# A five-stage layer on one core: the second half's delta-rule pieces laid anew over tiles 0 to 7 of the third attention, and the image products spread behind tiles 0 to 5 of the first

**Profile.** The page is one execution under the profiler, slowest core; times in us unless marked ns, Lnnn a source line. Parts: engine busy times, 40 slices in busy tenths (PEclk is TensorE's granted clock), DMA queues, the critical chain, the costliest instruction groups (busy, mean ns, idle before and its releaser), DMA issues.

```text
span 683.6 us, 18663 instructions
## 1 busy us (share of the span) xinstructions
PE 431.1 (63%) x8198; PEld 333.0 (49%) x8198; DVE 412.1 (60%) x960; ACT 271.3 (40%) x646; POOL 129.7 (19%) x120
## 2 busy tenths in 40 slices
PE   5788776967612657876856732687768774308960
PEld 2665443645310435666745632476657663206740
DVE  0378696899999315337777858446475645603545
ACT  2444447433424436463432451446354452003420
POOL 3112011010000011111101201012112333460560
PEclk9989899985755769997986967679899996557995
DMA  9911000000000000000000000330000000012216
GB/s 301 276 42 34 2 1 2 3 4 4 2 1 0 1 3 1 2 3 2 4 1 2 4 1 0 119 128 3 1 2 10 10 13 20 28 52 49 59 37 187
DMA packets 24073, 24.23 MB, mean 35 GB/s; under 512 B 3920, under 2 KB 20112, under 8 KB 23672
## 3 DMA queue, kind: packets, MB, share of 16 engines
q1 hardware_dynamic: 22200, 19.66, 9.9%
q0 software_dynamic: 1792, 3.38, 1.5%
HBM read 14.71 MB, written 8.32 MB: 34 GB/s over the span
## 4 chain that ended last, share of the span: by engine, by line
PE 37%; DVE 29%; issue 15%; ACT 9%; POOL 5%; DMA 4%; SPq 1%; POOLq 0%; DVEq 0%; ACTq 0%
PE PS L673 6%; PE PS L717 4%; ACT AR L971 3%; POOL xscr L415 3%; PE PS L620 3%; PE PS L527 3%; DVE AR L1205 3%; PE PS L709 2%; PE PS L807 2%; DVE AR L1149 2%; DVE AR L1296 2%; DMA W<-w 2%; DVE AR L1203 2%; PE PS L814 2%; DVE AR L1256 2%
## 5 line engine op out<-in xcount | busy, mean ns | idle before, releaser
L673 PE MATMUL PS<-XT,W 128*128 128x128 f32 x512 | 83.6, 330 | 18.9 <-ACT AR L971 13.8
L673 PEld LDWEIGHTS PS<-XT,W 128*128 128x128 f32 x512 | 77.8, 238 | 25.3 <-ACT AR L971 16.9
L971 ACT ACTIVATE AR<-PS,W 128x128 f32<-128x128 f32 x256 | 69.5, 369 | 32.9 <-PE PS L673 32.7
L394 POOL TENSOR_TENSOR AR<-AR,SM 128x544 f32<-128x544 f32 x16 | 18.6, 1160 | 263.3 <-DVE SM L1307 263.3
L1295 DVE COPY AR<-ak 64x32 f32<-64x32 f32 x32 | 6.1, 191 | 78.0 <-ACT AR L971 70.7
L401 POOL TENSOR_TENSOR AR<-AR,Cn 128x1024 f32<-128x1024 f32 x16 | 30.8, 1922 | 72.3 <-DVE AR L1323 72.3
L620 PE MATMUL PS<-AR 32*32 32x32 f32 x2048 | 23.9, 205 | 28.6 <-issue 28.1
L1078 ACT ACTIVATE AR<-PS,W 128x308 f32<-128x308 f32 x32 | 16.6, 517 | 63.2 <-PE PS L807 63.2
L717 PE MATMUL PS<-AR,W 128*128 128x128 f32 x256 | 40.3, 322 | 0.0
L374 POOL TENSOR_TENSOR AR<-AR,SM 128x528 f32<-128x528 f32 x16 | 17.1, 1070 | 115.6 <-DVE SM L1105 115.6
L620 PEld LDWEIGHTS PS<-AR 32*32 32x32 f32 x2048 | 21.9, 116 | 33.3 <-issue 33.2
(11 more groups left out here) (242 smaller groups left out, 1011.2 us busy)
## 6 DMA issues: line engine op xcount, KB each, us to landing
AR<-fc SPq DMA_DIRECT2D x2, 2048.0 KB, 11.0
W<-w SPq DMA_DIRECT2D x1, 3702.5 KB, 15.1
yscr<-AR SPq DMA_DIRECT2D x8, 256.0 KB, 5.0
AR<-yscr SPq DMA_DIRECT2D x8, 256.0 KB, 4.0
xscr<-AR SPq DMA_DIRECT2D x1, 1225.5 KB, 17.1
Cn<-cst SPq DMA_DIRECT2D x1, 1066.5 KB, 7.9
AR<-xscr SPq DMA_DIRECT2D x16, 64.5 KB
XT<-xT SPq DMA_DIRECT2D x4, 256.0 KB, 9.2
```

The costliest lines, as they stand in the source:

```text
L673: ins = mm(PS[:, c // 4, (c % 4) * P:(c % 4 + 1) * P], wt(name, c * P, (c + 1) * P), x, start=True, stop=True)
L971: ins = A(dst[:, c, :], PS[:, c // 4, (c % 4) * P:(c % 4 + 1) * P], ACT.Identity, bias=wt(bias, c, c + 1))
```

**Starting point.**

- median of 3 runs: 684.95 us (679.07 to 689.96)
- profiled execution, its own time: 685.39 us
- its span: 683.6 us
- granted TensorE clock, mean: 0.791
- PE busy: 431.1 us (63%)
- DVE busy: 412.1 us (60%)
- ACT busy: 271.3 us (40%)
- POOL busy: 129.7 us (19%)

**Task.**

```python
a = cond(x, image)                      # 16 heads of 8, causal, image key and value in front
x = x + delta(a)                        # silu(conv(q, k, v)); per 32-row chunk:
#   A = inverse of (I + strict lower part of beta k k^T), solved row by row
#   u = A (beta v); o = (q k^T kept lower) u
#   branches = fir_short(v), fir_long(v), o, v
#   w = softmax(gate + alpha * (mean + std + max of each branch) / 3)
#   delta = rmsnorm(sum of w * branch) @ o_proj
y = cond2(x, image)                     # keys: image, the row before, the row, the row after
out = x + ffn(y)                        # router, top 2, capacity, gelu experts, weighted sum
```

**Patch.** In the first attention the image products, all behind tile 0 before (their outputs behind tiles 1 and 3), are cut in six and stand behind tiles 0 to 5. The first two chunks' query and key projections both come ahead of tile 0, and the other two at tiles 6 and 8.

In the third attention the second half's pieces move. TensorE: the short filter joins the readings in tile 2, and the long filter, the solve and the read-out each come a tile earlier (3, 4, 5). VectorE: the turning of the gram matrix moves into tile 0, the system into the end of tile 1, the row-by-row inverse into tiles 2 to 4, the statistics of the delta branch into tiles 5 and 6, its logits to the end of tile 6, and half of the mixing into tile 7. ScalarE: the gelus stand before the last silus, and the steps of the tail (square, root, exponential of the gate) are split; the root stands between the query and the key evictions of tile 7, the exponential behind the key evictions. The weighing of tile 7 is done ahead of the output projection, not within tile 8. `system` and `delta_stats` are cut into parts that compute the same.

```diff
...
@@ -466,30 +466,32 @@
             mm(bank(4, 1, 2 * NB), wt("cproj"), wt("bv1"), start=True, stop=True).then_inc(s_img, 1)
             q_proj(0)
             k_proj(0)
-            def image_projected():
+            q_proj(1)
+            k_proj(1)
+            def image_projected(r):
                 pe.wait_ge(s_vie, 1)
-                for t in range(T):
+                pe.wait_ge(s_qsw, 2)
+                pe.wait_ge(s_ksw, 8)
+                for t in range(8 * r, 8 * r + 8):
                     if t % 4 == 0 and t >= 8:
                         pe.wait_ge(s_z1, t // 4 - 1)
                     ins = mm(PS[0:64, 6 + (t // 4) % 2, (t % 4) * P:(t % 4 + 1) * P], vie[:, J * t:J * t + J, :], wt("cproj"), start=True, stop=True)
                     if t % 4 == 3:
                         ins.then_inc(s_z1p, 1)
-            def image_values():
+            def image_values(i):
                 pe.wait_ge(s_wb, 16)
                 pe.wait_ge(s_z1, 4)
-                for i, name in enumerate(("wk3", "wv3")):
-                    for c in range(C3):
-                        ins = mm(bank(6 + i, NB, NB * c), wt(name, c * P, (c + 1) * P), wt("condT"), start=True, stop=True)
+                for c in range(C3):
+                    ins = mm(bank(6 + i, NB, NB * c), wt(("wk3", "wv3")[i], c * P, (c + 1) * P), wt("condT"), start=True, stop=True)
                 ins.then_inc(s_ak, 1)
             def image_output(r):
                 pe.wait_ge(s_ak3, 2)
                 if r:
-                    pe.wait_ge(s_qsw, 2)
-                    pe.wait_ge(s_ksw, 8)
+                    pe.wait_ge(s_z2s, 1)
                 for i in range(8):
                     h = 8 * r + i
                     o = 64 * (h % 2)
@@ -559,16 +561,15 @@
             def tile1(t, pieces=()):
                 if t < T:
-                    if t in (2, 5, 8):
-
-                        n = (t + 1) // 3
-                        if n < 3:
-                            pe.wait_ge(s_z2s, n)
+                    if t in (6, 8):
+
+                        if t == 6:
+                            pe.wait_ge(s_z2s, 2)
                         else:
                             pe.wait_ge(s_qsw, 3)
                             pe.wait_ge(s_ksw, 12)
-                        q_proj(n)
-                        k_proj(n)
+                        q_proj(t // 2 - 1)
+                        k_proj(t // 2 - 1)
                 if 3 <= t < T + 3:
                     project(t - 3)
                 if t < T:
@@ -731,7 +732,7 @@
                         pe.wait_ge(c_ts, 2 * t)
                     proj3(t, "wq3", c_q)
                     proj3(t, "wk3", c_k)
-                if t >= 1:
+                if t >= 1 and t != TH:
                     image3(t - 1)
                     weigh3(t - 1)
                 if t < T:
@@ -749,20 +750,19 @@
                      15: (short,), 16: (long,)}
             for t in range(T + 3):
                 tile1(t, FIRST.get(t, ()))
-                if t == 0:
-                    image_projected()
-                    image_values()
-                if t in (1, 3):
-                    image_output(t // 2)
+                if t < 6:
+                    (image_projected, image_values, image_output)[t // 2](t % 2)
             proj(1, *HEAD[1])
             solved(0)
             read_out(0)
             out_proj(0)
             pe.wait_ge(s_z2, 16)
             pe.wait_ge(b_hc, 6)
-            SECOND = {0: (lambda h: gates(h, 0, 1, 2, 3), gram), 1: (sums,), 2: (readings,), 3: (short,), 4: (long,), 5: (solved,), 6: (read_out,)}
+            SECOND = {0: (lambda h: gates(h, 0, 1, 2, 3), gram), 1: (sums,), 2: (readings, short), 3: (long,), 4: (solved,), 5: (read_out,)}
             for t in range(TH):
                 tile3(t, SECOND.get(t, ()))
+            image3(TH - 1)
+            weigh3(TH - 1)
             out_proj(1)
             def count(k, s, a, b):
@@ -888,8 +888,8 @@
                 if 2 <= t < T + 2:
                     turned(t - 2)
                     weighed(t - 2)
-                if t in (2, 5, 8):
-                    k_masked((t + 1) // 3)
+                if t in (6, 8):
+                    k_masked(t // 2 - 1)
                 for piece in last:
                     piece(0)
@@ -945,9 +945,11 @@
                     b = await_full(act, half, "u", c)
                     freed(A(chunk(WH, c).rearrange("p b c -> p (b c)"), bank(b), ACT.Copy), half, "u", c)
-            def delta_variance(half):
+            def delta_square(half):
                 act.wait_ge(b_dd, half + 1)
                 A(DV[half][3], DV[half][3], ACT.Square).then_inc(b_ddsq, 1)
+
+            def delta_root(half):
                 act.wait_ge(b_std, half + 1)
                 A(sd, sd, ACT.Sqrt, scale=1.0 / (D2 - 1)).then_inc(b_stds, 1)
@@ -1000,17 +1002,21 @@
                 act.wait_ge(c_yt, t + 1)
                 A(Y[:, t, 0:D], bank(5, P), ACT.Copy).then_inc(c_ytm, 1)
-            def tile3(t, pieces=()):
+            def tile3(t, pieces=(), middle=(), later=()):
                 if t < T:
                     if t == 0:
                         act.wait_ge(c_zero, 1)
                     project3s(t, qs, "bq3", c_q, c_qs)
-                if t >= 1:
+                if t >= 1 and t != TH:
                     image3s(t - 1)
                 if t < T:
                     if t >= 1:
                         act.wait_ge(c_kx, t)
+                    for piece in middle:
+                        piece(1)
                     project3s(t, kpl, "bk3", c_k, c_ks)
+                for piece in later:
+                    piece(1)
                 if t >= 1:
                     weighed3(t - 1)
                 if t < T:
@@ -1028,41 +1034,46 @@
             act.wait_ge(s_c, 16)
             k_masked(0)
-            for i in range(4):
-                act.wait_ge(s_z1p, i + 1)
-                A(Z1[:, 4 * i:4 * i + 4, :].rearrange("p t c -> p (t c)"), PS[0:64, 6 + i % 2, :], ACT.Copy).then_inc(s_z1, 1)
-            act.wait_ge(s_wb, 16)
-            act.wait_ge(s_ak, 1)
-            for c in range(C3):
-                A(ak3[:, c * NB:(c + 1) * NB], bank(6, NB, NB * c), ACT.Identity, bias=wt("bk3", c, c + 1))
-            for c in range(C3):
-                ins = A(av3[:, c * NB:(c + 1) * NB], bank(7, NB, NB * c), ACT.Identity, bias=wt("bv3", c, c + 1))
-            ins.then_inc(s_ak3, 2)
-            A(al3, wt("alE"), ACT.Copy, scale=1.0 / 3.0)
-            A(wt("opT"), wt("opT"), ACT.Copy, scale=wt("onw"))
+            k_masked(1)
+
+            def image_projected(r):
+                for i in range(2 * r, 2 * r + 2):
+                    act.wait_ge(s_z1p, i + 1)
+                    A(Z1[:, 4 * i:4 * i + 4, :].rearrange("p t c -> p (t c)"), PS[0:64, 6 + i % 2, :], ACT.Copy).then_inc(s_z1, 1)
+
+            def image_values(i):
+                act.wait_ge(s_wb, 16)
+                act.wait_ge(s_ak, i + 1)
+                for c in range(C3):
+                    ins = A((ak3, av3)[i][:, c * NB:(c + 1) * NB], bank(6 + i, NB, NB * c), ACT.Identity, bias=wt(("bk3", "bv3")[i], c, c + 1))
+                ins.then_inc(s_ak3, 1)
+
+            def image_output(r):
+                act.wait_ge(s_z2p, r + 1)
+                for o in range(2):
+                    ins = A(Z2s[:, 8 * r + o:8 * r + 8:2, :], PS[0:64, 6 + o, :].rearrange("p (h c) -> p h c", c=P), ACT.Copy)
+                ins.then_inc(s_z2s, 1)
+
             FIRST = {9: (lambda h: taps(h, ("k", 0)),), 10: (lambda h: taps(h, ("q", 0), ("v", 0)),), 11: (lambda h: taps(h, ("k", 1), ("q", 1)),),
                      12: (lambda h: taps(h, ("v", 1)),)}
             LAST = {11: (lambda h: silus(h, *HEAD[0][:5]),), 12: (gelus, lambda h: silus(h, ("v", 1))), 13: (by_channel,), 14: (norms,),
                     15: (lambda h: filtered(h, 0, "fs"),), 16: (lambda h: filtered(h, 1, "fl"),)}
             for t in range(T + 3):
                 tile1(t, FIRST.get(t, ()), LAST.get(t, ()))
-                if t in (1, 3):
-                    r = t // 2
-                    act.wait_ge(s_z2p, r + 1)
-                    for o in range(2):
-                        ins = A(Z2s[:, 8 * r + o:8 * r + 8:2, :], PS[0:64, 6 + o, :].rearrange("p (h c) -> p h c", c=P), ACT.Copy)
-                    ins.then_inc(s_z2s, 1)
+                if t < 6:
+                    (image_projected, image_values, image_output)[t // 2](t % 2)
+            A(al3, wt("alE"), ACT.Copy, scale=1.0 / 3.0)
+            A(wt("opT"), wt("opT"), ACT.Copy, scale=wt("onw"))
             taps(1, *HEAD[1])
-            for rest in (solved, variances, delta_variance, gate_exp, finish):
+            for rest in (solved, variances, delta_square, delta_root, gate_exp, finish):
                 rest(0)
             silus(1, *HEAD[1][:4])
-            SECOND = {0: (lambda h: silus(h, *HEAD[1][4:]), gelus), 1: (by_channel,), 2: (norms,), 3: (lambda h: filtered(h, 0, "fs"),), 4: (lambda h: filtered(h, 1, "fl"),),
```

(66 more changed lines are left out.)

**Predicted.** No engine was taken as full where the change acts; order is what costs. About -20 us in the third attention and 5 us saved at the head make -25 us at best, -22 after give-back: 663 us, between 648 and 677.

**After the run.** Faster: a run takes 4.0% less time than it did.

The changed kernel takes 655.88 us (median of 4 runs, 655.05 to 660.52), the kernel before 686.9 us beside it. The ratio is 0.960, with a 95% interval of 0.950 to 0.970: faster, and clear of the spread of the runs; the two medians alone are 31 us apart, and the interval leaves 21 to 35 us. The profiled spans are 683.6 and 654.7 us, 28.9 us apart.

The account below looks back on a forecast made before the run.

Parts of the forecast that it names:

- The head: First attention: with 2 us of image work in each tile, tiles 0 to 5 should save 5 us.
- Tiles 0 to 8 of the third attention: Third attention, first key copy of tile 0 to that of tile 8: 211 us before, about -20 us in sum.
- tile 0: Third attention: gelus no longer wait behind silus, gram matrix turned in an empty VectorE gap; 4 us less.
- tile 1: Third attention: sigmoid and root tables come on ScalarE ahead of the next evictions; plus 2 us.
- tile 2: Third attention: takes a second diagonal product; plus 6 us.
- tile 3: Third attention: lighter by 4 us.
- tile 4: Third attention: now waits for the inverse; plus 2 us.
- tile 5: Third attention: with solve and read-out a tile earlier, falls from 30 to about 22 us.
- tile 6: Third attention: with read-out a tile earlier and the root between evictions, falls from 31 to about 19 us.
- tile 7: Third attention: half of the mixing (about 4 us) inside it, partly in a 1.9 us gap, gives 2 us.
- TensorE's wait for the inverse: Third attention: moves from tile 5, 7.7 us, to tile 4, about 4 us.
- The allowance of 3 us for unseen waits and a lower clock: Whole kernel: unseen waits and a lower granted clock take back some of -25 us at best, leaving -22 us.

Follow-up runs that it names:

- the new spread alone: The changed kernel with the first attention put back as it was, leaving only the third attention's part of the change; 664.34 us against 686.5, ratio 0.9675.

**Why the prediction was right, and where its steps were off.**

**The outcome.** 663 us were forecast, between 648 and 677; the kernel takes 655.9 us. Direction and range hold. The move was undersized: 22 us forecast, 31 by medians and 28.9 by the spans. A tile's time below runs from the first copy of its keys on VectorE to that of the next tile.

**The main cause.** Of the 28.9 us between the spans, 13.2 come from tile 6 of the third attention, the largest net gain; 4.7 come from the head, 3.0 from tiles 0 to 5 together, 1.9 from tile 7, 5.1 from tile 8 and 1.0 from what follows. Before the change, ScalarE took the root and the exponential of the gate ahead of the query evictions of tile 7, and both waited for a chain of the delta branch (the read-out's result, one of the four branches that are weighted) that had started late: the deviations and spreads of the other branches, the read-out, the delta branch's means, square, spread and logits. TensorE needs those evictions for its next projections and waited 11.08 us for them. After the change it waits 0.34 us, and tile 6 falls from 31.0 to 17.8 us. By TensorE's rows 10.7 of these 13.2 us are the wait, about 3.3 the read-out that left the tile, and 2.7 matmuls at a higher clock; some 3.8 are given back, as VectorE's logits of the tile before hold TensorE up at the tile's start (2.3) and the root with its table load stands between the evictions (1.5).

Undoing single parts showed the shares: with ScalarE's steps alone put back the tile takes 22.1 us and the wait is 4.82 us; with the read-out put back into tile 6, and the means and peak behind it, 23.8 us and 2.85; with both 25.5 us and 7.20 us. The remaining 5.5 us up to 31.0 go with the deviations and spreads, by the traces only. The whole kernel with both put back takes 662.29 us, ratio 0.969 against 0.960, with intervals that overlap. With only the first attention changed, the wait stays (12.85 us) and the tile takes 31.0 us.

**The head, 5 us forecast: about that or somewhat more.** The image products spread behind tiles 0 to 5 bring the third attention 4.7 us forward in the changed kernel. At the mask of tile 8 it was 6.7 us; 2.5 were given back by tile 15, with a lower TensorE clock from tile 8 to 15 (0.81 granted against 0.86). The head alone took 676.36 us against 686.5, more than its trace shows (5.8 us of span), with four runs that lie 10 us apart. One pair of traces says little here: the six kernels with the new head start the third attention at 224.3 to 229.8 us, the two with the old one at 233.0 and 237.4, 7.5 us apart on average.

**Tiles 0 to 8 of the third attention, 20 us forecast: 18.0 measured.** The terms, forecast and measured in us: tile 0 -4 and -2.9; tile 1 +2 and +2.2; tile 2 +6 and +8.8; tile 3 -4 and -5.1; tile 4 +2 and +5.2; tile 5 -8 and -11.3; tile 6 -12 and -13.2; tile 7 -2 and -1.9. The signs are all right. With the first attention put back, the same pieces saved 23.2 us, so the 18.0 of one profile is not to be read closer than some 5 us. Tiles 2 and 4 were undersized. In tile 2, the filter that joined the readings waits for their banks, pauses twice more for no reason that the profile shows, and the projections behind it run mostly at the low clock (0.58 granted). Timeline of the kernel after, TensorE:

```profile
289.76 1.71 PE L621 MATMUL PS<-AR,W 32*32 32x32 f32 x112 [1.99 <-DVE AR L1209]
293.14 1.93 PE L621 MATMUL PS<-AR,W 32*32 32x32 f32 x128 [1.67 <-issue]
296.59 0.44 PE L621 MATMUL PS<-AR,W 32*32 32x32 f32 x16 [1.52 <-issue]
...
297.51 6.35 PE L674 MATMUL PS<-XT,W 128*128 128x128 f32 x32
```

That is 2.0 us of wait, and 32 matmuls in 6.35 us, where two halves in tile 8 took 1.95 and 2.19. Tile 4 depends on the run: 26.7 us in this profile, 23.7 to 25.1 in five other kernels with the same pieces in it. Over tiles 0 to 5 the whole shift of inverse, filters and solve saved 3.0 us: it moves the waits, and the profit is that the chain of the delta branch starts a tile earlier. TensorE's wait for the inverse, one of its terms, came out as forecast: about 4 us in tile 4 for 7.7 in tile 5, and 4.2 measured.

**A row misread.** In the chain of waits of the kernel before, a row of 22.15 us of "issue" was taken for time in which TensorE has nothing. It is the gap between two steps of GpSimd, and TensorE is busy for 9.7 of those 22.2 us. The gain for tile 6 came out close all the same (12 us forecast, 13.2 measured), because its size was the way down to about 19 us, near the 19.3 of a tile in which nothing waits, not the row. In part that is luck: the 19.3 us hold a diagonal product, and tile 6 has none after the change, while some 3.8 us were given back there. The row to read was TensorE's own wait for the evictions, 11.08 us.

**The step that failed: nothing was forecast from tile 8 on.** 6.1 us came from there, 5.1 of them from tile 8 to 9 (19.2 to 14.1 us). Before, TensorE's clock was down in that tile. Windows of the kernel before (start and end in us, length, busy time of PE, PEld, DVE, ACT, POOL, granted clock, DMA share, GB/s):

```profile
438.00:444.00 6.00, 4.81 (x90) 4.05 (x88) 0.00 (x0) 4.52 (x18) 0.00 (x0) 0.96 0.91 317
444.00:450.00 6.00, 3.39 (x75) 2.58 (x75) 2.23 (x6) 2.10 (x5) 0.00 (x0) 0.90 0.99 382
450.00:456.00 6.00, 5.54 (x26) 5.25 (x26) 0.99 (x3) 1.44 (x3) 1.09 (x1) 0.50 0.02 6
```

The same stretch of the kernel after:

```profile
416.50:421.00 4.50, 3.19 (x25) 2.74 (x24) 0.00 (x0) 4.08 (x16) 0.00 (x0) 1.00 0.63 202
421.00:427.00 6.00, 4.67 (x91) 4.03 (x92) 3.06 (x7) 2.69 (x7) 1.10 (x1) 1.00 1.05 409
427.00:435.00 8.00, 5.14 (x70) 4.62 (x74) 4.79 (x9) 6.15 (x19) 1.89 (x1) 1.00 0.28 106
```

At 0.50 granted (1.2 GHz) the output's 16 matmuls took 3.78 us, at 1.00 (2.4 GHz) 2.05. With the head alone changed, tile 8 to 9 took 18.6 us, with the new spread alone 14.1, so it goes with the spread. The new order of tile 7's weighing brings 1.5 us of it: put back into tile 8 the tile takes 15.6 us, with a gap of 1.22 us in the scores, but the clock stays up. With ScalarE's steps and the read-out put back, and the weighing in its new place, the scores have no gap, yet the granted clock from them to the output is 0.67, and the tile takes 15.7 us. Why the clock fell before and not now stays open. The allowance of 3 us for unseen waits and a lower clock went the wrong way: the mean granted clock rose from 0.791 to 0.796, and TensorE's busy time fell by 7.3 us.

**Tile 7, 2 us forecast: 1.9.** Half of the mixing stands in it now, 5.4 us long where about 4 were forecast, and meets a step of GpSimd. Timeline of the kernel after, VectorE (L1274, four multiplications each):

```profile
393.38 3.39 DVE L1274 TENSOR_TENSOR AR<-AR,SM 128x512 f32<-128x512 f32 x4
...
403.49 2.50 DVE L1274 TENSOR_TENSOR AR<-AR,SM 128x512 f32<-128x512 f32 x4
```

GpSimd's subtraction starts at 393.54 us, and the first group takes 0.9 us longer than the second; before, the first group met GpSimd's spreading step and took 4.17 us against 2.49. The Trainium skill, "SBUF — State Buffer", section "Who interferes with whom", says that a VectorE instruction with two SBUF inputs contends with a GpSimd instruction that reads SBUF; this trace agrees (0.9 us lost here, 1.7 before).

**What to carry to other kernels.**

Where each engine runs its program in order, a late step of a side chain is costly when it stands in front of an eviction that TensorE needs: here an 11 us wait fell to 0.3 when the evictions were taken first and the chain was started a tile earlier. To size such a move, take the waiting engine's own row with its releaser, not the length of a gap in the chain, and sum over all tiles: tiles 0 to 5 changed by up to 11 us each and by 3 us together. Add a term for TensorE's clock, since the matmuls behind a closed wait also ran faster (2.19 against 3.78 us for 16). And take one profile's tile times as good to a few us only: the same pieces from tile 0 to 8 saved 18.0 us in one kernel and 23.2 in another.

**What the runs showed of the hardware.**

- A table switch on ScalarE cost little more than its load: in tile 7 of the kernel after the step before ends at about 384.34 us, the load runs 384.35 to 385.63, and the root starts at 385.65. The Trainium skill, "ScalarE: Activation LUTs", section "What ACT_TABLE_LOAD costs", gives 1283 ns for the load, which agrees with the 1.28 us here, and 1380 ns of drain with it, 2.66 us in all; between these two short steps no drain shows, and the measurement decides: the switch with its root took 1.5 us between the two evictions.
- Behind a longer wait TensorE's matmuls ran at a lower granted clock in these kernels: the second 16 of tile 7's projections took 3.78 us at 0.50 behind the wait of 11.08 us in the kernel before and of 4.82 with ScalarE's steps put back, and 2.19 us at 1.00 behind the 0.34 us of the kernel after.
- The clock behind the same work differs from kernel to kernel: the 32 projections at the end of tile 5 took 4.2 to 6.2 us in four kernels with the read-out ahead of them in that tile, and 5.7 and 6.9 us in the two without it.
